# Low parts of the split maps in two portions, and the gate's chunk loads issued one step sooner

## What was changed

The low part of the first strip's maps was one subtraction over 2048 columns after the fourth product of a step. Now its first 1024 columns are made there and its other 1024 after the sixth product; the band's low part stays where it was. TensorE waits for both portions ahead of the next step. Each portion waits for the buffer's last reader by itself. SyncE issues the loads of a chunk in the turn of the step before, after that step's stores; the loads' own waits (stores of the quarter landed, the buffer read) are unchanged, and so is the step in which TensorE uses the chunk.

```diff
@@ sync: load_maps
                     if kind == 0:
-                        sp.wait_ge(x_lo, was + 1)
+                        sp.wait_ge(x_lo, 2 * (was + 1))
@@ sync: the loop over steps
                 if 0 <= t - 2 < STEPS:
                     store(t - 2)
-                if t in chunk_at:
-                    load_chunk(chunk_at[t])
+                if t + 1 in chunk_at:
+                    load_chunk(chunk_at[t + 1])
@@ tensor: filters
                     pe.wait_ge(b_lo, t + 1)
-                    pe.wait_ge(x_lo, t + 1)
+                    pe.wait_ge(x_lo, 2 * (t + 1))
@@ vector
-            def low_parts(t):
-                slot = GS * t % XR
+            def low_band(t):
                 dve.wait_ge(b_hi, t + 1)
                 if t >= 2:
                     dve.wait_ge(z_done, NU * (t - 2) + LAST_UNIT[0] + 1)
                 nc.vector.tensor_tensor(band_lo[t % 2][:, :], band[t % BR][:, :],
                                         band_hi[t % 2][:, :].bitcast(F32), ALU.subtract).then_inc(b_lo, 1)
+
+            def low_maps(t, part):
+                slot = GS * t % XR
+                cols = slice(XN // 2 * part, XN // 2 * (part + 1))
                 dve.wait_ge(x_hi, t + 1)
-                nc.vector.tensor_tensor(xq_lo[t % 2][:, :], xq[slot][:, :],
-                                        xq_hi[t % 2][:, :].bitcast(F32), ALU.subtract).then_inc(x_lo, 1)
+                if t >= 2:
+                    dve.wait_ge(z_done, NU * (t - 2) + LAST_UNIT[0] + 1)
+                nc.vector.tensor_tensor(xq_lo[t % 2][:, cols], xq[slot][:, cols],
+                                        xq_hi[t % 2][:, cols].bitcast(F32), ALU.subtract).then_inc(x_lo, 1)
@@ vector: set-up, then the loop over the units of a step
-            low_parts(0)
+            low_band(0)
+            low_maps(0, 0)
+            low_maps(0, 1)
@@
                     if u == 3 and t + 1 < STEPS:
-                        low_parts(t + 1)
+                        low_band(t + 1)
+                        low_maps(t + 1, 0)
+                    if u == 5 and t + 1 < STEPS:
+                        low_maps(t + 1, 1)
```

## The computation

```
B, C, H, W = 16, 64, 56, 56        # float32
def block(x):
    v = layernorm_over_channels(x)                    # eps 1e-6
    r = relu(batchnorm(w1 @ v + b1))                  # 64 -> 16 channels
    ker = w2 @ r + b2                                 # 7*7 taps for each of 16 groups, per pixel
    out[g, d] = sum over i, j of xpad[4g+d, h+i, w+j] * ker[g, 7i+j, h, w]
    x = x + out                                       # "involution": 7x7, a kernel per pixel
    t = tokens(x)                                     # 50176 tokens of 64
    n = layernorm(t)
    top_w, top_i = top_k(n @ Wg + bg, 2); top_w = softmax(top_w)
    y = sum over the two experts e of top_w * (gelu(n @ W1[e] + b1[e]) @ W2[e] + b2[e])
    return from_tokens(t + y)
```

## Baseline

| | |
|---|---|
| median of 3 runs | 2345.65 us |
| profiled execution | 2343.3 us, span 2341.0 us |
| TensorE, VectorE, ScalarE, GpSimd busy | 83%, 64%, 36%, 41% of the span |
| TensorE clock granted, mean | 0.903 |
| TensorE, VectorE busy, 900 to 1100 us | 187.92, 165.22 us |
| DMA share and rate, 900 to 1100 us | 0.76, 199 GB/s |
| DMA share and rate, 420 to 500 us (no gate yet) | 0.74, 184 GB/s |

### One profiled run, no edit

The page is one execution under the profiler, slowest core; times in us unless marked ns, Lnnn a source line. Parts: engine busy times, 40 slices in busy tenths (PEclk is TensorE's granted clock), DMA queues, the critical chain, the costliest instruction groups (busy, mean ns, idle before and its releaser), DMA issues. The chain is left out here.

```text
span 2341.0 us, 34530 instructions
## 1 busy us (share of the span) xinstructions
PE 1949.4 (83%) x10208; PEld 1204.9 (51%) x10208; DVE 1503.0 (64%) x2687; ACT 839.1 (36%) x1540; POOL 960.6 (41%) x1011
## 2 busy tenths in 40 slices
PE   8976898979899999999999984307899898898955
PEld 5753444435455555555555544305566666666634
DVE  3444566656878868887778886524566666666634
ACT  3431121112222322222122222205666666666730
POOL 6201000000342522333313437764777777777750
PEclk9987999999989999999999995558999999999986
DMA  9967776777877777777777733227888888888749
GB/s 287 192 136 193 187 183 175 194 178 195 200 201 195 208 198 204 195 211 199 195 191 205 205 91 110 62 86 225 248 250 255 253 249 242 256 250 257 233 136 370
DMA packets 284717, 474.16 MB, mean 203 GB/s; under 512 B 116144, under 2 KB 188387, under 8 KB 261565
## 3 DMA queue, kind: packets, MB, share of 16 engines
q1 hardware_dynamic: 247965, 423.23, 67.2%
q0 software_dynamic: 30528, 34.27, 5.3%
q10 hardware_dynamic: 6048, 14.57, 1.7%
HBM read 392.67 MB, written 81.93 MB: 203 GB/s over the span
## 5 line engine op out<-in xcount | busy, mean ns | idle before, releaser
L967 POOL DMA_INDIRECT token_rows<-gate_rows,gate_index x392 | 411.6, 1050 | 973.6 <-DVE gate_index L1286 859.9
L1166 DVE TENSOR_TENSOR prod<-z_ps,r_all 119x896 f32<-119x896 f32 x512 | 545.0, 1084 | 181.8 <-PE z_ps L1079 157.0
L1498 POOL DMA_INDIRECT mixed<-exp_mix,exp_xt x474 | 486.5, 1026 | 207.8 <-issue 136.5
L1083 PE MATMUL z_ps<-xq,band 112*119 112x448 f32 x1024 | 443.4, 570 | 39.4 <-DVE prod L1166 39.4
L1521 ACT ACTIVATE exp_hid<-exp_h_ps,exp_pack 128x384 f32<-128x384 f32 x632 | 331.0, 579 | 24.6 <-PE exp_h_ps L1565 23.7
L1565 PE MATMUL exp_h_ps<-exp_tok,exp_pack 128*128 128x384 f32 x1264 | 268.0, 355 | 66.6 <-issue 61.6
L1083 PEld LDWEIGHTS z_ps<-xq,band 112*119 112x119 f32 x1024 | 187.3, 191 | 248.5 <-issue 182.9
L1565 PEld LDWEIGHTS exp_h_ps<-exp_tok,exp_pack 128*128 128x128 f32 x1264 | 217.5, 191 | 163.0 <-issue 157.4
L999 ACT ACTIVATE ob<-o_ps 128x448 f32<-128x448 f32 x64 | 34.9, 545 | 624.9 <-PE o_ps L1096 624.9
L1577 PE MATMUL exp_y_ps<-exp_hid,exp_pack 128*64 128x384 f32 x1264 | 242.4, 505 | 0.0
L1096 PE MATMUL o_ps<-prod,pick 119*32 119x448 f32 x2048 | 239.3, 560 | 0.9 <-DVE prod L1166 0.3
(11 more groups left out here) (205 smaller groups left out, 2113.4 us busy)
## 6 DMA issues: line engine op xcount, KB each, us to landing
xq<-xs SPq DMA_DIRECT2D x192, 896.0 KB
exp_pack<-packs SPq DMA_DIRECT2D x316, 321.5 KB
exp_xt<-token_rows SPq DMA_DIRECT2D x158, 120.0 KB
xs<-xpad SPq DMA_DIRECT2D x32, 448.0 KB, 5.8
xin<-in_x_dram SPq DMA_DIRECT2D x8, 1568.0 KB, 11.5
co<-ob SPq DMA_DIRECT2D x512, 24.5 KB
merge_yt<-mixed ACTq DMA_DIRECT2D x28, 448.0 KB, 6.1
mixed<-exp_mix,exp_xt POOLq DMA_INDIRECT x474
```

The source lines that it names most:

```text
L967: pool.indirect_dma_start(out=token_rows[:, :], out_offset=bass.IndirectOffsetOnAxis(ap=index[b % RR][:, j:j + 1], axis=0), in_=rows[b % R ...
L1083: mm = nc.tensor.matmul(zt, band[t % BR][rows_in, at:at + MF], maps, start=True, stop=True)
L1166: nc.vector.tensor_tensor(prod[(NU * t + u) % PR][:, :, :].rearrange("p m (d x) -> p m d x", d=D), z_ps[(NU * t + u) % 3][0:MF, :, 0:CN].r ...
L1498: pool.indirect_dma_start(out=mixed[:, :], out_offset=bass.IndirectOffsetOnAxis(ap=xt[t % XT][:, j, ROW_ID:ROW_ID + 1].bitcast(U32), axis= ...
```

## Expected

The prediction took TensorE and SyncE's DMA queue as almost level bounds in the gated steps. From 2345.65 us it took 15 for the chunk's wait and 2 for the split: about 2328 us, range 2295 to 2350.

## Timing with the edit

About level: a run takes 0.38% more time than it did.

Over 40 runs each, the changed kernel takes 2355.2 us (median) and the kernel before 2345.09 us; the ratio is 1.0038, with a 95% interval of 1.0026 to 1.005. Faster was forecast, 2328 us. Ratios here are taken over the fast runs, so without the one slow run of the kernel before (2514.15 us), and are not quotients of the medians.

What follows compares the result with a forecast made beforehand.

Steps and rivals of the forecast that it cites:

- TensorE and SyncE's queue run almost level: Gated steps: TensorE busy over nine tenths of the time, SyncE never resting in a step of about 18.5 us.
- the chunk's wait vanishes and part of it comes back as a wait for the maps: TensorE, 540 to 1389 us: the 49.5 us chunk wait goes, 30 to 35 us return at the maps, 15 us stay gained.
- SyncE would wait at each quarter's first chunk for a store just issued: SyncE at quarter entries: named only as a way to end slower, 5 us a quarter together with VectorE's second half.
- the sentence on how the forecast could fail: SyncE and VectorE cost 0.3 us a step and 5 us a quarter, nothing gained: about 2380 us; slower by over 0.5%, 0.08.
- the split brings about 2 us: VectorE's 2.29 us subtraction becomes two of about 1.15 us; its next product comes about 1.1 us sooner, 2 us perhaps overall.
- the tail and the expert stage stay: After 1400 us and in the expert stage: no change, as chunk loads there are issued one after another anyway.

## Looking back

### Why the prediction was wrong, and what the kernel does

**The main cause.** The kernel became 0.4% slower (2355.2 us against 2345.09 us, ratio 1.0038) because SyncE now stands still at each quarter's first chunk. That chunk needs the quarter's stores in memory; a step sooner, the last of them have only just been issued and lie behind a step of map loads, so SyncE issues nothing for 12.05, 11.02 and 10.84 us. Behind it in program order are the next maps, and the queue runs dry for some 2.5 us each time in a loop that the queue paces: from 500 to 1300 us no packet is under way for 7.6 us instead of 0.1. The kernel before with nothing but these waits added took 2351.08 us against 2341.35 us, ratio 1.0036 (1.0018 to 1.0055), which is the whole loss as far as the intervals tell. The changed kernel with only the quarters' first chunks loaded in their old turn took 2341.6 us against 2346.77 us, ratio 0.9985. Of the 27 us by which the forecast missed, some 14 are gain that did not come (17 forecast, 3 found) and some 10 are this stall, an estimate from these runs.

The Trainium skill, page "DMA: Bandwidth & Descriptors", section "Anatomy of one DMA — SWDGE (gpsimd) path", says in general of DMA engines that they "do not wait on semaphores": the wait is served on the issuing sequencer. The trace agrees: no map load was issued during the 12.05 us in which SyncE waited for the stores.

**That TensorE and SyncE's queue run almost level: right, though the queue is not full on all its engines.** Loading the third strip's maps at half width, 448 KB a step less, without touching the engines' work, took the kernel from 2346.06 to 2242.57 us. In the prediction this was said, and then not used to the end. It took the long issue times as the sign of a full queue; yet once a step the DMA share falls to some 0.07 (504 to 508 us in the kernel before), while a map load is being issued. From 500 to 1300 us at most one packet is under way for 120.0 us in all. What the loop waits for is then the one engine that finishes last, a reading of these records that no run tested.

**That the chunk's wait vanishes and part of it comes back as a wait for the maps: right in kind, wrong in size.** The forecast gave back 30 to 35 of 49.5 us and kept 15 us. It is the term that failed first. From 540 to 1389 us TensorE's 49.5 us for the chunk went to 0 and its wait for products, behind the maps, rose from 9.8 to 83.1 us. Without the gap (the quarters' first chunks back in their old turn) the rest of the change leaves 0.15%, some 3 us, not resolved from zero; the interval ends at 0.37%, 9 us, so the 15 us kept are excluded. The steps agree: 38 to 50 took 228.8 us before and 228.0 us after. As the queue sets the pace, the same bytes had to pass in each step, whichever of them were asked for first. The wait was a symptom of bytes more than of lateness, as it fell from 60.0 to 16.1 us over the span when bytes were taken away and nothing was asked for sooner.

A rule of the same page of the Trainium skill, "DMA: Bandwidth & Descriptors", section "Issuing engines are not separate DMA queues", is that transfers issued by several engines run on the same 16 DMA engines and interleave. By it, handing the chunk to another engine's queue would free SyncE of the wait but not the loop of its bytes; no run here shows that.

**That SyncE would wait at each quarter's first chunk for a store just issued: seen, and left out of the sum.** This term stood at nothing in the sum. It was named only in the sentence on how the forecast could fail, at 5 us a quarter and together with 0.3 us a step. Its size there was right to a factor of two: some 10 us in all for three entries inside the loop, where that sentence had 15. Had the sum been 2345.65 + 10 with nothing gained, it would have hit. The row to read was the length of the stores' own issue, 5.9 to 11.0 us for eight small transfers: it says how much work lies ahead of what is issued now, and so how long a wait on it lasts.

**That the split brings about 2 us: too small to be seen, and its mechanism doesn't show.** Alone it gave 2345.54 us against 2346.77 us, ratio 1.0001 (0.9977 to 1.0025). VectorE's early half frees it 1.1 us sooner, but the loop is not paced there: TensorE's wait for products was 43.0 us with the split alone and 39.4 us before, and from 300 to 520 us, where the saving was looked for, 19.5 and 17.0 us.

**That the tail and the expert stage stay: right as far as one can see.** From ScalarE's last split of maps to the end of the span are 976 us before and 981 us after. In the profiled executions of all eight kernels it is 975 to 989 us, so a few microseconds there would not be noticed.

### What to carry to other kernels

Before issuing a load sooner, ask whether the queue in front of it paces the loop: long issue times of small transfers are the sign. Here 448 KB a step less gave 4.4%, in part perhaps by the clock, which rose too, and an earlier request nothing that could be seen. A mean DMA share of 0.77 did not speak against it here, where at most one packet was under way for 120 of 800 us and the loop was still paced by its transfers. And look at what the load itself waits for: SyncE issues in order, and its wait for a store just issued lasted 11 to 12 us here and held everything behind it, so the items with such a dependence (here the first chunk of each quarter) are to be left late while the rest may move. A wait that disappears from TensorE is not a gain until the distance between equal points of two steps gets shorter.

### What was not expected

- One wait in a queue-paced loop is cheap in one place and dear in another. The kernel before had TensorE idle for up to 10.5 us at a quarter's first chunk; taking that idle time away (steps 19 to 20: 27.5 us before, 20.3 us after) won nothing in the end. That the queue had used such an idle time to run ahead fits the rates, and was not tested by itself.
- In nearly every step some DMA engine is at work alone, some 3 us a step. At the end of that time the trace's records show the band's rows, 952 bytes each, going one behind the other as on one engine (25 in a microsecond), until the next maps begin. A band load spread over all engines could shorten the step; no run tried it.
- With 448 KB a step less, TensorE's granted clock went from 0.94 to 0.99 between 500 and 1300 us, while its waits went down. A mean of 0.99 says that it stood nearly always at the upper of its two levels, 2.4 and 1.2 GHz. Steps settled at 16.9 and 18.2 us in turn. In the kernel before, many steps had these same two lengths, with a step of 20 to 22 us in between.
- Halves of a VectorE subtraction cost a little: 1218 ns each at 1024 columns (155.9 us for 128) against 2287 ns for one at 2048 (146.3 us for 64).
